# Output layer norm of a product-key expert stage: moments from PSUM on VectorE, normalisation on ScalarE one tile later

**Trace summary.** One profiled execution on the slowest core, in us unless ns is written; L12 is line 12 of the kernel. 1 busy time (PEld: TensorE's weight loads), 2 busy tenths in 40 slices (PEclk: granted clock), 3 DMA queues, 4 the chain that ended last, 5 costly groups with the idle time before them and its releaser, 6 DMA issues.

```text
span 899.7 us, 19525 instructions
## 1 busy us (share of the span) xinstructions
PE 823.3 (92%) x4403; PEld 590.5 (66%) x4467; DVE 709.7 (79%) x4193; ACT 707.7 (79%) x1239; POOL 379.7 (42%) x475
## 2 busy tenths in 40 slices
PE   5896889999749899999999999998999999999997
PEld 4332556656318577777777777676877777777776
DVE  3365666852165699999999999916999999999982
ACT  3785453545678899899889988879989988998886
POOL 0100014323023465565556555633555655555552
PEclk9998999999999899999999999999999999999999
DMA  7000000000000000000000000000000000000000
GB/s 208 1 0 0 0 1 0 0 1 0 0 0 2 0 4 5 3 3 6 3 3 3 6 3 4 7 5 0 5 5 3 6 3 3 3 6 3 3 7 7
DMA packets 13978, 7.25 MB, mean 8 GB/s; under 512 B 1372, under 2 KB 13808, under 8 KB 13936
## 3 DMA queue, kind: packets, MB, share of 16 engines
q1 hardware_dynamic: 13936, 6.78, 2.8%
HBM read 4.68 MB, written 2.10 MB: 8 GB/s over the span
## 4 chain that ended last, share of the span: by engine, by line
DVE 49%; PE 24%; issue 16%; ACT 6%; DVEq 2%; DMA 1%; SPq 1%; POOL 0%; ACTq 0%; POOLq 0%
DVE arena L1229 9%; PE ps L502 7%; DVE arena L1256 5%; DVE arena L1234 5%; DVE arena L1224 5%; DVE arena L1297 4%; DVE arena L1252 3%; PE ps L646 3%; DVE arena L1263 3%; DVE arena L1243 3%; PE ps L670 2%; PE ps L505 2%; PE ps L671 2%; PE ps L672 2%; DVE att_lo L1290 1%
## 5 line engine op out<-in xcount | busy, mean ns | idle before, releaser
L505 PE MATMUL ps<-ident,arena 128*128 128x128 f32 x1933 | 294.3, 275 | 9.3 <-DMA arena<-in_x 9.0
L955 ACT ACTIVATE arena<-ps,arena 128x512 bf16<-128x512 f32 x384 | 268.5, 700 | 19.9 <-PE ps L693 19.8
L505 PEld LDWEIGHTS ps<-ident,arena 128*128 128x128 f32 x1933 | 242.5, 142 | 57.5 <-issue 15.1
L962 ACT ACTIVATE arena<-ps,arena 128x512 f32<-128x512 f32 x384 | 270.6, 705 | 0.4 <-PE ps L699 0.3
L693 PE MATMUL ps<-sel,att_lo 128*128 128x512 f32 x384 | 199.1, 519 | 6.9 <-DVE att_lo L1290 3.4
L445 POOL TENSOR_TENSOR arena<-arena 128x512 f32<-128x512 f32 x64 | 82.0, 1281 | 206.5 <-DVE arena L1297 206.5
L436 POOL TENSOR_TENSOR arena<-arena 128x512 f32<-128x512 f32 x128 | 131.6, 1050 | 24.6 <-PE ps L505 20.3
L699 PE MATMUL ps<-arena,neg_ident 128*128 128x512 bf16 x320 | 122.2, 382 | 0.0
L1297 DVE SCALAR_TENSOR_TENSOR arena<-ps,arena 128x512 f32<-128x512 f32 x128 | 94.8, 740 | 28.2 <-PE ps L502 28.2
L693 PEld LDWEIGHTS ps<-sel,att_lo 128*128 128x128 f32 x384 | 73.2, 191 | 51.2 <-ACT arena L962 35.2
L1229 DVE MATCH_REPLACE8 arena<-arena 128x32 f32<-128x32 f32 x512 | 82.7, 172 | 0.0
(11 more groups left out here) (186 smaller groups left out, 1441.4 us busy)
## 6 DMA issues: line engine op xcount, KB each, us to landing
arena<-in_x SPq DMA_DIRECT2D x4, 512.0 KB, 6.2
out<-arena SPq DMA_DIRECT2D x32, 64.0 KB, 1.5
arena<-in_table_down SPq DMA_DIRECT2D x1, 512.0 KB
arena<-in_ffn_wq SPq DMA_DIRECT2D x1, 512.0 KB, 7.2
w<-in_W SPq DMA_DIRECT2D x2, 256.0 KB, 5.4
up<-in_table_up SPq DMA_DIRECT2D x1, 512.0 KB, 6.0
wsq<-in_squares SPq DMA_DIRECT2D x1, 320.0 KB
arena<-in_keys SPq DMA_DIRECT2D x2, 64.0 KB
```

The lines of the kernel that those rows point to most:

```text
L505: return mm(dst, src, idn, is_transpose=True, start=start, stop=stop, skip_group_check=True)
L955: f(pen[n % 2], ps[:, n % RING, :], ACT.Relu, bias=cutb[q][:, h:h + 1], scale=-BIG).then_inc(S["a_pen"], 1)
L962: f(mexp[n % 2], ps[:, n % RING, :], ACT.Exp, bias=nbias[q][:, h:h + 1]).then_inc(S["a_exp"], 1)
```

**Old kernel.**

- Time, median of 3: 900.52 us (899.59 to 901.85)
- Profiled execution: 899.7 us span
- TensorE matmul: 823.3 us busy (92%)
- TensorE weight load: 590.5 us (66%)
- VectorE: 709.7 us (79%)
- ScalarE: 707.7 us (79%)
- GpSimd: 379.7 us (42%)
- Chain that ended last: VectorE 49%, TensorE 24%, issue 16%, ScalarE 6%

**Task.**

```python
# x2: (4096, 128), the tokens after the first block; xn: their scaled unit vectors
q   = (xn @ wq.T)                               # 8 heads, two half queries each
sim = q . keys                                  # 2 x 32 key scores for each head
scores, pk = top_k(all pair sums of the two top-16 lists, 16)
h   = gelu(xn . table_down[indices]) * softmax(scores)
out = sum over heads and picks of h * table_up[indices]
x   = layernorm(x2 + out)                       # mean and variance over the 128 features, eps 1e-5
```

**Patch.** The SBUF copy `usum` of the output goes away. VectorE takes the moments from PSUM as soon as the last product is done. GpSimd computes rstd and then, as a second operation, shift = -mean * rstd, both in two buffers by parity of the tile. ScalarE writes rstd * x + shift from PSUM to the output buffer, in slot 1 of the tile after the one in which the moments were taken (for the last two tiles of a group, at the group's end). TensorE waits for that write before it puts new scores or outputs in bank 7.

```diff
@@ -239,10 +239,10 @@
         pen = [wk(HALF // 2).bitcast(BF16) for _ in range(2)]
         mexp = [wk(HALF) for _ in range(2)]
         ztT = [wk(NEXP).rearrange("p (b t) -> p b t", b=EB) for _ in range(2)]
-        usum = wk(P)
         stats = wk(6)
         mv = wk(2)
-        veps, rstd = wk(1), wk(1)
+        veps = wk(1)
+        rstd, shift_out = ([wk(1) for _ in range(2)] for _ in range(2))
         res = [wk(P) for _ in range(2)]
         wgt = [wk(HALF) for k in range(2 * ND)]
         assert at[0] <= arena.shape[1], at[0]
@@ -274,7 +274,7 @@
 
             "xn_in", "x2_in", "sim_mm", "sim_evac", "split_ok", "sp_turned", "sp_evac", "tau_ok", "gap_ok", "gap_exp",
             "sum_ok", "ln_ok", "bias_ok", "uv_sub", "uv_exp", "a_fill", "a_pen", "a_acc", "a_exp", "a_turned",
-            "d_fill", "d_wgt", "d_cut", "d_sum", "d_turned", "ct_used", "out_mm", "out_evac", "var_ok", "rstd_ok",
+            "d_fill", "d_wgt", "d_cut", "d_sum", "d_turned", "ct_used", "out_mm", "var_ok", "rstd_step", "rstd_ok",
             "res_ok", "stored0", "stored1")}
 
 
@@ -444,9 +444,13 @@
                 pool.wait_ge(S["d_cut"], t * (2 * ND) + (hf + 1) * ND)
                 g.tensor_tensor(wgt[hf * ND], wgt[hf * ND], wgt[hf * ND + 1], ALU.add).then_inc(S["d_sum"], 1)
 
-            def rsqrt(t):
+            def rsqrt(t, q):
                 pool.wait_ge(S["var_ok"], t + 1)
-                g.tensor_tensor(rstd, veps, half_neg[:, :], ALU.pow).then_inc(S["rstd_ok"], 1)
+                need(pool, S["res_ok"], t - 1)
+                g.tensor_tensor(rstd[q], veps, half_neg[:, :], ALU.pow).then_inc(S["rstd_step"], 1)
+                need_apart(pool, S["rstd_step"], t + 1, passed)
+                g.tensor_scalar(shift_out[q], mv[:, 0:1], rstd[q], -1.0, ALU.mult,
+                                ALU.mult).then_inc(S["rstd_ok"], 1)
 
             def tile(t, q, first, then=None):
                 products(t, 0)
@@ -463,7 +467,7 @@
                 if comes(t + 1):
                     shift(t + 1, 1 - q)
                 if not first:
-                    rsqrt(t - 1)
+                    rsqrt(t - 1, 1 - q)
 
 
             copy_xn(0, 0)
@@ -491,7 +495,7 @@
                     step.turn(t0 + TG - 2 + p, first, 1)
 
                     tile(t0 + TG - 2 + p, p, False, (grp + 1) * CG + p if grp + 1 < GROUPS else None)
-                rsqrt(t0 + TG - 1)
+                rsqrt(t0 + TG - 1, 1)
 
 
         @block.tensor
@@ -728,6 +732,7 @@
                 if part == 0:
                     pe.wait_ge(S["ct_used"], 2 * t + 2)
                     pe.wait_ge(S["sim_evac"], scored)
+                    need(pe, S["res_ok"], t)
                 for n in range(n4 * part, n4 * part + n4):
                     mm(ps[:, 7, 0:P], ztT[q][:, n, :], up[:, n, :], start=(n == 0), stop=False, skip_group_check=True)
                 if part == 3:
@@ -754,7 +759,7 @@
                         d_turn(t, 0)
                     if n == 2 and comes(t + 2):
                         pe.wait_ge(S["sim_evac"], t + 2)
-                        need(pe, S["out_evac"], t - 1)
+                        need(pe, S["res_ok"], t - 1)
                         scores(t + 2, q)
                     if n in OUT_SLOTS and not first:
                         outputs(t - 1, 1 - q, OUT_SLOTS.index(n), t + 3 if comes(t + 2) else TILES)
@@ -781,7 +786,7 @@
                 else:
                     pe.wait_ge(S["d_cut"], 2 * ND * t0)
                     pe.wait_ge(S["ct_used"], 2 * t0)
-                    pe.wait_ge(S["out_evac"], t0)
+                    pe.wait_ge(S["res_ok"], t0)
                     hidden_values(grp, (0, CG // 2))
                 pe.wait_ge(S["hid_done"], len(HB[0]) + (grp + 1) * CG * EB)
                 tile(t0, 0, True)
@@ -974,12 +979,12 @@
                 need(act, S["d_wgt"], 2 * ND * t)
                 f(euv, uv, ACT.Exp).then_inc(S["uv_exp"], 1)
 
-            def out_copy(t):
-                act.wait_ge(S["out_mm"], t + 1)
-                need(act, S["res_ok"], t)
-                f(usum, ps[:, 7, 0:P], ACT.Identity).then_inc(S["out_evac"], 1)
-
-            def tile(t, q, first):
+            def normalise(t, q):
+                act.wait_ge(S["rstd_ok"], t + 1)
+                need(act, S[f"stored{q}"], 8 * (t - q))
+                f(res[q], ps[:, 7, 0:P], ACT.Identity, bias=shift_out[q], scale=rstd[q]).then_inc(S["res_ok"], 1)
+
+            def tile(t, q, first, second=False):
                 for n in range(2 * NA):
                     if n == 0:
                         act.wait_ge(S["tau_ok"], t + 1)
@@ -991,8 +996,8 @@
                         a_weight(t - 1, 1 - q, 2 * NA - 1)
                     if n == 4 and comes(t + 2):
                         scores_out(t + 2, q)
-                    if n == 8 and not first:
-                        out_copy(t - 1)
+                    if n == 1 and not first and not second:
+                        normalise(t - 2, q)
                     if n == 8 and comes(t + 1):
                         gap_exp(t + 1)
                     if n == 9 and comes(t + 1):
@@ -1013,14 +1018,15 @@
                     log_sum(0)
                     factors(0)
                 tile(t0, 0, True)
-                tile(t0 + 1, 1, False)
+                tile(t0 + 1, 1, False, True)
                 with act.Fori(t0 // 2 + 1, (t0 + TG) // 2 - 1) as i:
                     for p in range(2):
                         tile(i * 2 + p, p, False)
                 for p in range(2):
                     tile(t0 + TG - 2 + p, p, False)
                 a_weight(t0 + TG - 1, 1, 2 * NA - 1)
-                out_copy(t0 + TG - 1)
+                normalise(t0 + TG - 2, 0)
+                normalise(t0 + TG - 1, 1)
 
 
         @block.vector
@@ -1305,21 +1311,17 @@
                                 hidden[:, n * hf:n * hf + n, bass.ds((t - t0) * P, P)], ALU.mult).then_inc(S["ct_used"], 1)
 
             def moments(t):
-                dve.wait_ge(S["out_evac"], t + 1)
-                step.mark(v.bn_stats(stats, usum))
+                dve.wait_ge(S["out_mm"], t + 1)
+                step.mark(v.bn_stats(stats, ps[:, 7, 0:P]))
 
             def variance(t):
+                need(dve, S["rstd_ok"], t)
                 step.settle_apart(dve, passed)
                 step.mark(v.bn_aggr(mv, stats))
 
             def add_eps(t):
                 step.settle(dve)
                 v.tensor_scalar(veps, mv[:, 1:2], LN_EPS, None, ALU.add).then_inc(S["var_ok"], 1)
-
-            def normalise(t, q):
-                dve.wait_ge(S["rstd_ok"], t + 1)
-                need(dve, S[f"stored{q}"], 8 * (t - q))
-                v.tensor_scalar(res[q], usum, mv[:, 0:1], rstd, ALU.subtract, ALU.mult).then_inc(S["res_ok"], 1)
 
             def tile(t, q, first, t0):
                 nxt, r = t + 1, 1 - q
@@ -1361,8 +1363,6 @@
                     add_eps(t - 1)
                 if comes(t + 2):
                     best8(t + 2, q, 1)
-                if not first:
-                    normalise(t - 1, r)
 
             at = steps3
             for grp in range(GROUPS):
@@ -1395,7 +1395,6 @@
                 times_hidden(t0 + TG - 1, 1, 1, t0)
                 for stage in (moments, variance, add_eps):
                     stage(t0 + TG - 1)
-                normalise(t0 + TG - 1, 1)
                 at += step.n
```

**Effect.** The edit saved 1.7% of the run time.

The changed kernel takes 884.9 us (median of 4, 883.91 to 888.49) against 900.97 us for the kernel before on the same chip; the ratio is 0.9827, with a 95% interval of 0.9805 to 0.9849. That is 16 us less, inside the stated range and 6 us above the predicted time. The profiled execution, with a span of 886.7 us, is the slowest of the four.

A forecast was written before the change was run, and what follows sets the result against it. The prediction took VectorE to bound the loop, with TensorE close behind. From 900.5 us it took 24 us (0.8 us over 30 tiles) and added 2.5 us for the group ends: 879 us, range 867 to 893 us.

The forecast's parts named there:

- GpSimd's hold on the operation: Loop, VectorE's final subtract-and-scale: median 1048 ns against 343 ns fastest, the surplus read as a hold while GpSimd starts products.
- the step from 1.3 us to 0.8 us a tile: Loop: VectorE could give back about 1.3 us a tile, but only 0.8 us was taken as gain.
- the discount: Loop: not all 1.3 us expected, as TensorE is densely filled in output-product slots and ScalarE's floor is 16.4 us.
- the floor of the other engines: Loop: TensorE has some slack but is close behind VectorE, 17.73 us busy by modelled ends; ScalarE's floor is 16.4 us.
- the ends of the groups: Two group ends: chain of moments, power, GpSimd product (0.55 us) and ScalarE before the bank is free; 2.5 us charged.
- the count of tiles: Loop: the gain of 0.8 us a tile was taken over 30 tiles, 24 us.
- The rival that the prediction named: Loop: TensorE limits at 17.7 to 18.3 us, ScalarE's added 0.28 us cancels the gain; 904 us, chance 0.05 slower.

**Why the prediction was right in its time, and which steps were wrong.**

**What it said:** faster, because the final subtract-and-scale leaves VectorE, which bounds the loop over tiles; of 1.3 us a tile that VectorE could give back, 0.8 us would show, 24 us in 30 tiles, less 2.5 us at the ends of the two groups. The forecast was 879 us, the time is 884.9 us against 900.97 us before.

**The main cause** is the removed operation on VectorE. It took 0.97 to 1.07 us in 25 of the 32 tiles (0.35 us in the others, at the starts and ends of the groups), and VectorE was busy for 17.7 of a tile's 17.8 us. In the changed kernel every other VectorE step of a tile stands at the same distances, and the tile went from 17.82 us to 17.00 us. This 0.82 us is the operation less what it had covered: its 1.06 us overlapped the next instruction by 0.08 us, and a wait of 0.15 us for the end of the pick in front came to light.

**Right: GpSimd's hold on the operation.** In the kernel before, the operation's median was 1048 ns, and its fastest 343 ns. The prediction read the surplus as a hold by GpSimd's products, which start beside it. With VectorE reading the same numbers from PSUM, at the same place and beside the same products, the operation took 412 ns, never over 414, and the kernel 894.75 us. The 1.05 us was the length of one product (1.05 us), behind which it had to wait. By the Trainium skill ("SBUF — State Buffer", section "Who interferes with whom"), a VectorE instruction in a two-port mode and GpSimd take a shared pair of ports for a whole instruction, and whoever comes second is blocked; the traces agree for this pair, 1048 ns against 412 ns from PSUM. That the operation runs in such a mode no run shows directly. The hold is not gone from the kernel: a small addition on VectorE (128x8) still lasts 480 ns in the median beside a GpSimd product in the changed kernel, and 168 ns at its shortest.

**Wrong in its reason: the step from 1.3 us to 0.8 us a tile.** The prediction counted 0.26 us for a wait of the moments for ScalarE's copy, and then took a discount because TensorE and ScalarE would not follow. The moments' wait of 2.6 us in ten tiles was one wait of 2.56 us at the end of the first group, where nothing overlaps; in the loop the moments never waited, so there was nothing to win:

```profile
587.93 0.29 DVE L1309 BATCH_NORM_STATS2 arena<-arena 128x6 f32<-128x128 f32 x1 [2.56 <-ACT arena L980]
```

And the discount was not due: with eight more VectorE instructions left out of each tile (0.76 us), the tiles of the first group still shortened, to 16.84 us, so at 17.00 us VectorE's chain still set the pace. What reduced 1.06 us to 0.82 us was the overlap and the uncovered wait on VectorE itself. The number was right because two errors cancelled.

**Right for TensorE, though it did not act yet: the floor of the other engines.** The same run, with eight VectorE instructions fewer, shows TensorE close behind: at 16.84 us a tile VectorE waits for it once a tile, for 0.09 to 0.24 us. Had the change taken about 0.2 us more from VectorE, the discount would have begun. That of 0.76 us only 0.16 us came back is not TensorE's doing alone: 0.40 us went to two small VectorE additions that came to run beside a GpSimd product. For ScalarE the floor of 16.4 us did not show, as it still had 0.7 us a tile to spare. The prediction had read TensorE's slack from waits of its weight loads, which overlap the matmuls; the matmuls themselves waited for VectorE for only 2.8 us between 400 and 530 us in the kernel before, 0.4 us a tile.

**Missed in size: the ends of the groups.** The prediction charged 2.5 us for both. The border between the groups alone cost 4.28 us (58.46 us from the last moments of the first group to the first of the second, against 54.18). The GpSimd product that it estimated at 0.55 us took 0.26 us. The longer chain moments, epsilon, power, shift, write on ScalarE kept bank 7, and TensorE's wait before the hidden values grew from 0.76 us to 2.87 us. That is 2.1 us, near the charge. What the prediction left out is what TensorE does after standing idle: its granted clock was 0.66 in the next 3.6 us and 0.88 in the 4 us behind them, where the kernel before kept 1.00, and its matmuls took up to 628 ns instead of 389. The shares 0.66 and 0.88 are means of two levels: from 585 to 587 us the clock stands at 0.50 (1.2 GHz), from 588 us on at 1.00 (2.4 GHz). With the second group's hidden values in banks that are free, TensorE started without the wait, the clock stayed at 1.00, and the kernel took 880.99 us, 4 us less. This shows the border's cost as a whole, with the 0.76 us that the kernel before had waited too; the split between the wait and the slower clock is read from the profiles and not isolated. Four profiles with a wait of 2.4 us or more at this place all show the clock falling right behind it (to 0.57 to 0.66 in windows of 3.6 to 4 us), the two without such a wait don't. A shorter wait can be followed by a fall as well: behind the hidden values, where TensorE waits for 1.5 to 1.85 us, the clock fell in four of the six profiles and stayed at 1.00 in two. By the Trainium skill ("TensorE: Matmul & The Clock Gate", section "Part 1: The HAM clock gate"), an idle TensorE falls from 2.4 GHz to 1.2 GHz and comes back with activity; the profiles agree.

**Too high: the count of tiles.** The full 0.82 us was won in 22 steps from tile to tile, 18.1 us, and not in 30; the eight steps at the starts and ends of the two groups gave 2.5 us together (10.84 + 9.76 us in all, less 18.1). In the first step of each group nothing was to be won: the operation took only 343 ns there in the kernel before, as GpSimd's products hadn't begun, and the step was already 17.10 us (17.00 and 17.07 us after). 20.6 us less 4.3 us at the border and 0.4 us in the tail is 15.9 us; 16.1 us was measured. So the loop gave 3.4 us less than the 24 us forecast, and the ends cost 4.7 us instead of 2.5; these two make up 5.6 of the 5.9 us between 879 and 884.9.

**The rival that the prediction named,** ScalarE's added work in a busy slot, cost nothing that shows in the tile. The prediction took ScalarE's new operation for one of the size of the old copy; it takes 508 ns instead of 277 ns, ScalarE's busy time in a tile rose from 15.93 to 16.15 us (means of two tiles), and a wait of 1.3 us a tile in front of the former copy (41.4 us in 32 times) is gone; 0.6 us a tile of it came back as a wait of a later exponential for VectorE (19.3 us in 31 times). By the Trainium skill ("ScalarE: Activation LUTs", section "What ACT_TABLE_LOAD costs"), each per-partition pointer operand for scale or bias adds about 93 ns; two of them make an estimated 186 ns, and the lines show 231 ns more by the medians, 176 ns by the shortest.

**What to carry to other kernels.**

Before a wait or a duration is spread over a loop, look whether it occurs in every round: here a 2.6 us wait in ten tiles was a single one at the loop's end, and a guessed window of 18.3 us was not a tile of 17.8 us. If an operation on VectorE lasts as long as the GpSimd instruction beside it, and much less where that one isn't there, suspect a hold; here reading the source from PSUM removed it (1048 to 412 ns), and moving the operation to ScalarE, which had room, removed the rest. A hold can come back elsewhere when the order in time shifts: 0.40 us a tile, in the run with less work on VectorE. When a bank is kept longer, follow the chain to the place where nothing overlaps it, and charge TensorE's wait there together with the slower clock that follows it.

**What the runs showed that was not expected.**

VectorE's loop has a cost at the point where it goes back that depends on what stands there and isn't linked to any semaphore. In the kernel before and in the changed one neighbouring tiles differ by 0.1 us only. With the epsilon moved behind the pick VectorE stood idle there for 0.44 to 0.49 us in each round, and with the normalisation from PSUM for 0.20 to 0.24 us. The profile calls it "issue"; no instructions are loaded there round by round, and the cause stays open.

With eight VectorE instructions fewer in a tile, VectorE stood idle at that point for 2.8 to 3.1 us in each round of the second group and not in the first. There the DMA queues do load instructions, five packets of 8 KB for each wait and two of them at its start (25 from 665 to 840 us), against one such packet in the same stretch of the changed kernel. So VectorE most likely waited for instructions to be loaded again; that they were VectorE's is inferred from the times. A change that removes instructions from a loop can therefore cost more than it saves: this one took 894.39 us in its one execution, against 884.9 us (888.49 us at most) for the changed kernel. When "issue" time of some microseconds appears in a loop, look at the instruction rows of the DMA queues first.
